# VectorE's program of the block-form pairs woven: mask folds between the column tails, and two buffers in turn for every output quarter

### Which function is being tuned?

```python
w_masked = weight * repeat(block_mask, 32 x 32)     # a 32x32 block counts if its mask sum is > 0
x = x + layernorm(x) @ w_masked.T                   # first product, 4096 x 4096, 8192 tokens
xn = layernorm(x)
combine = top-2 of softmax(xn @ W_router.T), renormalised        # 8 experts, rank 16
x = x + xn @ W_base.T + b_base + 2 * sum_e combine_e * (xn @ A_e.T) @ B_e.T
```

### Which lines change?

In the first product's pairs VectorE's program is rewritten. The folds of the masks are single steps (`fold_mask`), put between other work so that a step seldom waits for the one before it (`mark`, `need`). The evictions of C22, C21 and C12 of pair p move to the start of the round of pair p+1, after P4 of pair p, together with C12's factor step. The second tile of the next pair is compared and multiplied directly behind the first. TensorE's `block_sums(2p+3)`, before inside P3, stands behind the statistics, ahead of U3. ScalarE's squares move behind its copies. Ahead of the pairs, mask tile 9 is reduced a round earlier and an activation sum moves. In the second product C22, C12 and C21 get two buffers in turn, as C11 had (the second ones in the memory of XE, which only the first product uses), with a semaphore for each; stores, copies and evictions wait for the store of two pairs ago instead of the last one. `factor_rows(1)` moves ahead of the third weight sum, and the eight transposes of the expanded combine factors from P4 of the first pair into its P3.

```diff
-        c22 = fb[:, 4 * EC:4 * EC + TH]
-        c12 = fb[:, 4 * EC + TH:4 * EC + 2 * TH]
-        c21 = fb[:, 6 * EC + 2 * TH:6 * EC + 3 * TH]
+        spare = XE[:].rearrange("p a k c -> p (a k c)")[:, 0:6 * TH].bitcast(F32)
+        c22 = [fb[:, 4 * EC:4 * EC + TH], spare[:, 0:TH]]
+        c12 = [fb[:, 4 * EC + TH:4 * EC + 2 * TH], spare[:, TH:2 * TH]]
+        c21 = [fb[:, 6 * EC + 2 * TH:6 * EC + 3 * TH], spare[:, 2 * TH:3 * TH]]
 
...
             for p in range(PW, HT):
                 m = p - PW + 1
-                squares(2 * p - 2)
                 a.wait_ge(mP1, m)
                 if p == PW:
                     a.wait_ge(sX1, NW)
+                else:
+                    a.wait_ge(mQf, m - 1)
                 a.activation(halves(m11), duo(0, 1), AF.Copy).then_inc(mP1c, 1)
                 a.wait_ge(mU2, m)
                 a.wait_ge(sX1, 2 * p)
                 a.activation(halves(mu2), duo(0, 1), AF.Copy).then_inc(mU2c, 1)
-                squares(2 * p - 1)
+                squares(2 * p - 2)
                 a.wait_ge(mP5, m)
                 a.activation(m12, bank(4), AF.Copy).then_inc(mP5c, 1)
+                squares(2 * p - 1)
                 a.wait_ge(mU3, m)
                 a.activation(halves(m22), duo(0, 1)[:, :, 0:TH // 2], AF.Copy).then_inc(mU3c, 1)
...
             def copy_p5(p):
                 a.wait_ge(sP5, p + 1)
-                if p >= 1:
-                    a.wait_ge(sSt[2], 16 * p)
-                a.activation(c12, bank(acc_c(p)), AF.Copy).then_inc(sP5c, 1)
+                if p >= 2:
+                    a.wait_ge(sSt[2][p % 2], 16 * (p // 2))
+                a.activation(c12[p % 2], bank(acc_c(p)), AF.Copy).then_inc(sP5c, 1)
...
+            def mark(ins):
+                nonlocal dv
+                ins.then_inc(sDv, 1)
+                dv += 1
+                return dv
+
+            def need(count):
+                v.wait_ge(sDv, count)
+
+            def fold_mask(n, wide):
+                m = MK[:, n % 2, :]
+                if wide == 2048:
+                    v.wait_ge(sM[n % 2], 16 * (n // 2 + 1))
+                if wide == 128:
+                    v.wait_ge(sBd, n - 1)
+                    v.tensor_tensor(ms[:, n % 2, :], m[:, 0:128], m[:, 128:256], op=ALU.add).then_inc(sRed, 1)
+                    return None
+                return mark(v.tensor_tensor(m[:, 0:wide], m[:, 0:wide], m[:, wide:2 * wide], op=ALU.add))
 
...
                 v.tensor_tensor(S2, S1, a11, op=ALU.subtract).then_inc(sWs, 1)
+                if p == 0:
+                    factor_rows(1)
                 v.tensor_tensor(a21, a11, a21, op=ALU.subtract).then_inc(sWs, 1)
...
-                if n < 7:
+                if n < 6:
+                    reduce_mask(n + 2)
                     x_sums(n - 2)
+                if n == 6:
+                    reduce_mask(8)
+                    reduce_mask(9)
             mask_weights(NW + 1)
+            x_sums(4)
             evict1_psum(NW - 1)
             masked_sums(PW)
...
-            for p in range(PW, HT):
-                m = p - PW + 1
-                last = p == HT - 1
-                cs1, cs2 = m11[:, 2 * EC - 2:2 * EC - 1], bank(1)[:, EC - 2:EC - 1]
-                if not last:
-                    reduce_mask(2 * p + 2)
+            cs1, cs2 = m11[:, 2 * EC - 2:2 * EC - 1], bank(1)[:, EC - 2:EC - 1]
+
+            for p in range(PW, HT + 1):
+                m, q = p - PW + 1, p - 1
+                tail, body, ahead = p > PW, p < HT, p < HT - 1
+                if tail:
+                    v.wait_ge(mP4, m - 1)
+                    v.scalar_tensor_tensor(m22, nbc[:, H2], cs2, m22, op0=ALU.mult, op1=ALU.add)
+                    v.wait_ge(mCf, m - 1)
+                    v.scalar_tensor_tensor(halves(m21), halves(nbc[:, H1]), cs2, duo(0, 1)[:, :, 0:TH // 2],
+                                           op0=ALU.mult, op1=ALU.add).then_inc(mAf, 1)
+                    v.scalar_tensor_tensor(m12, nbc[:, H2], cs1, m12, op0=ALU.mult, op1=ALU.add).then_inc(mQf, 1)
+                if ahead:
+                    f = fold_mask(2 * p + 2, 2048)
+                if tail:
+                    v.wait_ge(mAf, m - 1)
+                    r21 = times_rbc(m21, H1, same)
+                    r22 = times_rbc(m22, H2, same)
+                    v.wait_ge(mQf, m - 1)
+                    r12 = times_rbc(m12, H2, same)
+                if ahead:
+                    need(f)
+                    f = fold_mask(2 * p + 2, 1024)
+                if tail:
+                    need(r21)
+                    plus_x(m21, 2 * q + 1, H1, same)
+                    need(r12)
+                    plus_x(m12, 2 * q, H2, same).then_inc(sX1, 1)
+                    need(r22)
+                    plus_x(m22, 2 * q + 1, H2, same).then_inc(sX1, 1)
+                if not body:
+                    break
+                if ahead:
+                    need(f)
+                    f = fold_mask(2 * p + 2, 512)
                 masked_sum4(p)
+                if ahead:
+                    need(f)
+                    f = fold_mask(2 * p + 2, 256)
                 v.wait_ge(mP2, m)
                 v.wait_ge(mP1c, m)
                 v.tensor_tensor(halves(m11), halves(m11), duo(*acc_b), op=ALU.add).then_inc(mBf, 1)
+                if ahead:
+                    need(f)
+                    fold_mask(2 * p + 2, 128)
                 v.wait_ge(mBf, m)
-                own(v.scalar_tensor_tensor(data(m11), halves(nbc[:, H1]), cs1, data(m11), op0=ALU.mult, op1=ALU.add))
+                r11 = mark(v.scalar_tensor_tensor(data(m11), halves(nbc[:, H1]), cs1, data(m11),
+                                                  op0=ALU.mult, op1=ALU.add))
+                if ahead:
+                    f = fold_mask(2 * p + 3, 2048)
+                need(r11)
+                r11 = times_rbc(data(m11), H1, halves)
+                if ahead:
+                    need(f)
+                    f = fold_mask(2 * p + 3, 1024)
+                need(r11)
                 v.wait_ge(mP5, m)
-                x1_part(data(m11), 2 * p, H1, halves)
-                if not last:
+                plus_x(data(m11), 2 * p, H1, halves)
+                if ahead:
                     compare(2 * p + 2)
+                    need(f)
+                    f = fold_mask(2 * p + 3, 512)
+                    need(f)
+                    f = fold_mask(2 * p + 3, 256)
                     multiply(2 * p + 2)
-                    reduce_mask(2 * p + 3)
+                    need(f)
+                    fold_mask(2 * p + 3, 128)
+                    compare(2 * p + 3)
+                    multiply(2 * p + 3)
                 v.wait_ge(mU3c, m)
                 v.wait_ge(mD, m)
                 v.tensor_tensor(m22, m22, bank(5), op=ALU.add).then_inc(mDf, 1)
+                if ahead:
+                    lo = 128 * k_first(p + 1)
+                    at = slice(lo - 128 * KM, 128 * (HT - KM))
+                    u, l = W[:, (2 * p + 2) % NWB], W[:, (2 * p + 3) % NWB]
+                    a11, a21, a22 = u[:, lo:2048], l[:, lo:2048], l[:, 2048 + lo:4096]
+                    v.wait_ge(sMk, 2 * p + 2)
+                    v.wait_ge(mU2, m)
+                    v.wait_ge(mP5, m)
+                    f = mark(v.tensor_tensor(mS1[:, at], a21, a22, op=ALU.add))
                 v.wait_ge(mDf, m)
                 v.wait_ge(mP5c, m)
-                own(v.tensor_tensor(m22, m22, m12, op=ALU.add))
-                if not last:
-                    compare(2 * p + 3)
-                    multiply(2 * p + 3)
-                    masked_sums(p + 1)
+                r22 = mark(v.tensor_tensor(m22, m22, m12, op=ALU.add))
+                if ahead:
+                    need(f)
+                    v.tensor_tensor(mS2[:, at], mS1[:, at], a11, op=ALU.subtract)
+                    v.tensor_tensor(a21, a11, a21, op=ALU.subtract).then_inc(sMs, 1)
+                need(r22)
                 v.wait_ge(mP3, m)
                 v.wait_ge(mU2c, m)
                 v.tensor_tensor(halves(m12), data(mu2), halves(bank(4)), op=ALU.add).then_inc(mCf, 1)
-                v.wait_ge(mCf, m)
-                own(v.scalar_tensor_tensor(m12, nbc[:, H2], cs1, m12, op0=ALU.mult, op1=ALU.add))
-                if p < KM + KX:
-                    x1_part(m12, 2 * p, H2, same).then_inc(sX1, 1)
-                v.wait_ge(mP4, m)
-                v.scalar_tensor_tensor(halves(m21), halves(nbc[:, H1]), cs2, duo(0, 1)[:, :, 0:TH // 2],
-                                       op0=ALU.mult, op1=ALU.add)
-                v.scalar_tensor_tensor(m22, nbc[:, H2], cs2, m22, op0=ALU.mult, op1=ALU.add).then_inc(mAf, 1)
-                if p >= KM + KX:
-                    x1_part(m12, 2 * p, H2, same).then_inc(sX1, 1)
-                v.wait_ge(mAf, m)
-                x1_part(m21, 2 * p + 1, H1, same)
-                x1_part(m22, 2 * p + 1, H2, same).then_inc(sX1, 1)
 
...
-                    if n == NW - 1 and kt == 28:
```

(90 more changed lines are left out.)

### What does the profiler show before the change?

The page is one execution under the profiler, slowest core; times in us unless marked ns, Lnnn a source line. Parts: engine busy times, 40 slices in busy tenths (PEclk is TensorE's granted clock), DMA queues, the critical chain, the costliest instruction groups (busy, mean ns, idle before and its releaser), DMA issues.

```text
span 961.5 us, 16858 instructions; the slowest of 8 cores (955.2 to 961.5 us)
## 1 busy us (share of the span) xinstructions
PE 896.2 (93%) x6714; PEld 629.7 (65%) x6714; DVE 651.4 (68%) x874; ACT 140.8 (15%) x192; POOL 83.9 (9%) x123
## 2 busy tenths in 40 slices
PE   0659899999999999999999998999999999999997
PEld 0225566566767766666676675777777777777775
DVE  4013688888988888888873878555555666655564
ACT  0643000011111111111110110000000000000000
POOL 5200111100011011000000000000000000000000
PEclk9979999999999999999999999999999999999999
DMA  9999999999999999999954416666666666566631
GB/s 132 166 164 160 168 171 173 167 169 164 148 154 149 152 156 158 157 158 160 146 88 67 73 26 134 131 124 135 135 135 135 136 133 122 119 118 122 122 106 45
DMA packets 42973, 129.31 MB, mean 134 GB/s; under 512 B 2960, under 2 KB 7312, under 8 KB 42896
## 3 DMA queue, kind: packets, MB, share of 16 engines
q0 software_dynamic: 31344, 111.16, 72.2%
q1 hardware_dynamic: 11552, 17.08, 5.2%
HBM read 222.60 MB, written 16.78 MB: 249 GB/s over the span
## 4 chain that ended last, share of the span: by engine, by line
PE 64%; DVE 16%; DMA 9%; issue 6%; another core or an unknown queue 4%; DVEq 1%; ACT 0%; POOL 0%; POOLq 0%; ACTq 0%; SPq 0%
PE pbanks L935 20%; PE pbanks L926 13%; PE pbanks L925 13%; PE pbanks L930 7%; PE pbanks L931 7%; DMA MK<-mk_in 6%; PE pbanks L815 3%; DVE MK L457 2%; DMA W<-w_in 2%; DVE fb L643 1%; DVE W L597 1%; DVE MK L458 1%; DMA yt_out<-fb 1%; DVE MK L459 1%
## 5 line engine op out<-in xcount | busy, mean ns | idle before, releaser
L925 PE MATMUL pbanks<-X,W 128*128 128x258 bf16 x1096 | 245.6, 272 | 4.1 <-DVE fb L699 3.4
L926 PE MATMUL pbanks<-X,W 128*128 128x258 bf16 x1096 | 245.8, 274 | 0.0
L935 PE MATMUL pbanks<-X,W 128*128 128x512 bf16 x748 | 170.4, 382 | 3.7 <-ACT fb L424 3.7
L815 PE MATMUL pbanks<-X,W 128*128 128x344 bf16 x864 | 135.3, 314 | 21.6 <-DMA X<-xt_in 19.0
L930 PE MATMUL pbanks<-X,W 128*128 128x256 bf16 x648 | 144.7, 273 | 0.0
L931 PE MATMUL pbanks<-X,W 128*128 128x256 bf16 x648 | 144.6, 273 | 0.0
L815 PEld LDWEIGHTS pbanks<-X,W 128*128 128x128 bf16 x864 | 83.5, 99 | 69.4 <-issue 29.0
L935 PEld LDWEIGHTS pbanks<-X,W 128*128 128x128 bf16 x748 | 72.4, 98 | 84.2 <-issue 6.2
L925 PEld LDWEIGHTS pbanks<-X,W 128*128 128x128 bf16 x1096 | 107.5, 98 | 20.4 <-issue 5.4
L926 PEld LDWEIGHTS pbanks<-X,W 128*128 128x128 bf16 x1096 | 105.1, 96 | 16.2
L457 DVE TENSOR_TENSOR MK<-MK 128x2048 bf16<-128x2048 bf16 x32 | 39.0, 1220 | 58.5 <-DMA MK<-mk_in 58.5
(11 more groups left out here) (174 smaller groups left out, 1001.5 us busy)
## 6 DMA issues: line engine op xcount, KB each, us to landing
W<-w_in POOLq DMA_DIRECT2D x32, 1056.0 KB, 12.8
MK<-mk_in POOLq DMA_DIRECT2D x32, 1024.0 KB, 12.8
W<-w_in POOLq DMA_DIRECT2D x30, 1024.0 KB, 17.3
yt_out<-fb SPq DMA_DIRECT2D x64, 256.0 KB, 9.6
X<-xt_in POOLq DMA_DIRECT2D x16, 512.0 KB, 38.6
W<-w_in POOLq DMA_DIRECT2D x8, 256.0 KB, 50.9
W<-a_in POOLq DMA_DIRECT2D x1, 1024.0 KB, 10.0
cst<-cst_in SPq DMA_DIRECT2D x1, 146.0 KB, 2.2
```

What stands on the lines that cost most here:

```text
L815: ins = t.matmul(piece(slot, c), lhs(i, kt), src[:, kt, PC * c:PC * (c + 1)], start=start, stop=stop, skip_group_check=True)
L925: t.matmul(bank(acc[0])[:, 0:EC], lw, row[:, 0:EC], start=start, stop=stop, skip_group_check=True)
L926: return t.matmul(bank(acc[1])[:, 0:EC], lw, row[:, TH // 2:TH // 2 + EC], start=start, stop=stop, skip_group_check=True)
L935: return t.matmul(bank(acc), lw, row, start=start, stop=stop, skip_group_check=True)
```

### How fast was the old version?

| | us |
|---|---|
| time, median of 3 runs | 965.78 (964.88 to 966.29) |
| time of the profiled execution | 963.06 |
| its span, slowest core | 961.5 |
| PE busy | 896.2 (93%) |
| DVE busy | 651.4 (68%) |
| ACT busy | 140.8 (15%) |
| stretch 250 to 300: PE, DVE busy | 49.09, 44.25 of 50 |
| stretch 700 to 800: PE, DVE busy | 100.00, 59.93 of 100 |

### What happened to the run time?

Run time went up by 3.1%.

| | before | changed |
|---|---|---|
| time, median of 4 runs, us | 966.03 (964.88 to 966.35) | 995.79 (993.67 to 996.71) |
| span of the profiled execution, slowest core | 961.5 | 994.9 |
| mean granted clock of TensorE, by core | 0.989 to 0.992 | 0.973 to 0.982 |
| PE busy | 896.2 | 907.8 |
| DVE busy | 651.4 | 633.3 |

The ratio is 1.0307, 95% interval 1.0287 to 1.0327. The kernel became 30 us slower, where 8 were forecast. In some executions the cores of one die show a lower granted clock and the time is longer; the medians and differences here leave these out.

A forecast was written before the change was run, and what follows sets the result against it. TensorE was taken to bound the kernel almost everywhere, except early first-product pairs at VectorE's pace. The terms +4.5 + 12 - 1 - 7 gave +8.5 us, so about 974 us, with a range of 961 to 981.

The forecast's parts named there:

- the side: Whole kernel: forecast slower, with chance 0.76 of slower by over 0.2%, 0.20 of faster by over 0.2%.
- the early block sums wait for the fold, about 2.1 us a pair: First product's pairs: TensorE idles about 2.1 us in each of ten pairs, waiting for the second mask's fold.
- VectorE's path from P4 to the fold (16.5 us + 0.3): First product's pairs: VectorE's new order takes 16.5 us from tail start to second fold, plus 0.3 to start.
- TensorE's 14.7 us: First product's pairs: TensorE reaches the second mask's block sums some 14.7 us after the previous P4.
- the first pair, forecast to gain 1 us for want of a tail: First product, first pair: no tail stands ahead of it, so it gains 1 us.
- a pair then lasts 28.8 us and the pairs together lose 15.5: First product's pairs: four go from 27.67 to about 28.8 us (+4.5), six lose 2 each (+12), the first gains 1.
- the edits ahead of the pairs gain 0.8 us: Stretch before the first product's pairs: 0.8 us gained, counted within the about 7 us of gains.
- the second product gains about 6.3 us by its shorter waits: Second product: waits of 3.7 us (store of single C12 buffer) and 2.1 (factor rows) fall, 0.5 for LoRA factors.
- weaving brings at most 1.07 us in each early pair: Early first-product pairs: free weaving brings at most 1.07 us in each of five, from 27.67 to TensorE's 26.6.
- the case without a new wait: First product's pairs: VectorE reaches the second fold within 14.7 us, giving about 954 us; chance of faster 0.20.
- 7 from the rest: Outside the pairs: about 7 us gained, from second product waits of 3.7 and 2.1, LoRA factors 0.5, start 0.8.

### Why was the prediction wrong in its size, though the side was right?

Main cause, shown: in the first product's pairs TensorE's block sums of the second mask tile were moved ahead of U3, where the last fold of that mask, late in VectorE's program, is not ready. With that one line of TensorE's program put back and all the rest of the change kept, the kernel took 960.25 us instead of 995.79.

- **That the early block sums wait for the fold, about 2.1 us a pair: right.** The forecast set VectorE's path from P4 to the fold (16.5 us + 0.3) against TensorE's 14.7 us. Measured were 16.37 us for the path and a wait of 2.07 us at k = 6 (the pairs with six plain feature tiles); in the ten pairs 2.11 us falling to 0.92, 18.1 us together. Only the first pair, forecast to gain 1 us for want of a tail, waited too, 2.65 us.
- **That a pair then lasts 28.8 us and the pairs together lose 15.5: too small, and this is the step that failed.** The rounds took 30.46 us at k = 6, and the eleven rounds lost 29.1 us against the kernel before, with 16.5 forecast for them (the 15.5 have the first pair's gain of 1 us taken off). The sum priced the wait by its length and took every matmul step after it at full pace. Behind this wait of 2.07 us the granted clock was 0.55 over 3.8 us, so the engine ran near 1.2 GHz, and 1.7 us more went; in seven rounds of the slowest core it was so, at 0.55 to 0.65. With nine useless matmuls in the wait the clock stayed at 1.00, the round took the 28.8 us of the forecast, all eleven lost 18.9 us, and the kernel took 985.69 us. The trace of the kernel before already had this: behind its wait of 2.1 us the clock was 0.55 over 3.7 us.
- **That the edits ahead of the pairs gain 0.8 us: wrong in sign, and a second part of the miss.** The reduction of mask tile 9, a round earlier, had VectorE wait 4.77 us for that mask's DMA with an eviction and the masking of tile 8 behind it; the block sums, now at step 18 of the last plain tile instead of 28, waited 8.7 us for that masking, and the granted clock was 0.50 over the 3.8 us behind it. Putting these edits back together gained 7.0 us once the block sums in the pairs stood right (960.25 to 953.22), and 4.0 us while they did not, since the first pair's wait then grew from 2.65 to 7.83 us. How the 7.0 us divide among them is not shown.
- **That the second product gains about 6.3 us by its shorter waits: right in kind, too small.** With only this part in the kernel before, the time fell by 8.5 us. The forecast had the waits alone. The rest is put down to the clock: in the kernel before it was 0.55 for 3.7 us and 0.56 for 3.3 us behind the two longer waits, which is worth 3.2 us in all, and with the waits gone it stayed at 1.00.
- **That weaving brings at most 1.07 us in each early pair, down to TensorE's floor of 26.6 us: right in the floor, too high in the number of pairs.** With the block sums back, three rounds took 26.60 us where they had taken 27.67; the forecast had five such pairs. All eleven rounds together gained 2.5 us.

By the traces of the slowest cores the 30 us add up so: eleven rounds 29.1 (forecast 16.5), plain tiles and first pair some 10 (forecast a gain of 1.8), second product 9.7 gained (forecast 6.3).

With both misplaced parts put back the kernel took 953.22 us, 12.8 us under the 966.03 of before. The two do not simply add: the block sums were worth 35.5 us with the stretch ahead as changed, and 991.79 - 953.22 = 38.6 us with it put back. The 35.5 hold 20.7 us of waits and, by an estimate from eight windows at 1.7 us each, some 14 us of lowered clock. The forecast had 954 us for the case without a new wait, and the version with hardly one (0.87 us in the first pair) took 953.22, but that is in part luck: 5 us were to come from the pairs and 7 from the rest; the eleven rounds gave 2.3 (299.5 us in that version, 301.8 before), and the second product, by the trace, 10.0.

### What carries over to other kernels?

When work moves earlier in one engine's program, compute where its input stands in the other engine's program, from the event that starts both, and compare the two paths; VectorE idled 4 us in the rounds read here, and the loop still cost 35.5 us. Price a wait of TensorE by its length and by the clock behind it: look for earlier waits of that length, on all cores, and read the granted clock of the microseconds that follow. When two faults stand in a row, undoing the first alone can only move the wait to the second, so undo them together as well.

### What did the runs show of the hardware?

A wait of 2.07 us between matmuls was followed by a granted clock of 0.55 over 3.8 us, and on the slowest core of the changed kernel so it went in seven rounds running; one of 2.10 us in the kernel before did the same. So did one of 1.88 us (0.62 over the 4 us behind it). But the length of the wait does not settle it. On the eight cores of the changed kernel 47 of the 59 waits of 1.87 to 2.11 us in the pairs were followed by a lowered clock and 12 were not; on core 6, for one, the clock stayed at 1.00 behind a wait of 2.07 us that ended at 278.87 us, and the round took 28.79 us (262.25 to 291.04). What decides is not shown. None of the shorter waits for a fold (1.78 us at most) was followed by a lower clock. On the slowest core these were three, of 1.65, 1.34 and 0.92 us, late in the kernel: from 464 to 494 us, with the 1.34 us in it, the window reads:

```profile
464.00:494.00 30.00, 27.82 (x201) 18.72 (x201) 22.26 (x36) 4.17 (x6) 2.86 (x4) 1.00 0.86 146
```

The lowered clock is entered in the busy time: PE's rose from 896.2 to 907.8 us while its matmuls stayed 6714, which is a sign by which such a loss can be told from a mere wait.
